# Long tiles' probabilities turned by VectorE and carried through DRAM in the second attention of a four-layer kernel

### Which function is being tuned?

```python
x = x + attn_a(norm(x)); x = x + ffn(norm(x)); x = x + attn_b(norm(x)); x = x + ffn(norm(x))

# attn_b, NH = 16, D_K = 128, D_R = 64, D_V = 128, KV_LORA = 64, Q_LORA = 192
c, cp = x @ W_c, x @ W_cp
q_c, k_c, v = heads(cp @ W_qc), heads(c @ W_kc), heads(c @ W_v)
q_r, k_r = rope(heads(cp @ W_qr)), rope(x @ W_kr)           # k_r is shared by the heads
scores = concat(q_c, q_r) @ concat(k_c, k_r).T / sqrt(D_K + D_R)
probs = softmax(where(causal, scores, -inf))                # 1024 x 1024 for each head
attn = probs @ v + io                                       # io: a small sparse branch
out = attn @ W_o
```

### What does the change do?

Units of a pair now go short and long in turn (tiles 0, 4, 1, 5, 2, 6, 3, 7, with another order for the first and last pair). A short tile's probabilities are turned as before, by TensorE, and all copied by ScalarE. A long tile's are turned by VectorE in 32 by 32 blocks inside SBUF into a staging buffer; one DMA on SyncE's queue writes that to DRAM, and when both heads of the unit are there, four DMAs bring them back so that the 128 keys of a block lie on the partitions. TensorE then reads them as `4 x 32` columns. When a unit is summed comes from a table made ahead, which leaves 13 us for a long unit's way. Two staging buffers take the place of `x`, one buffer of what comes back that of `w_vo`: both are written to DRAM at the start and loaded again at the end, `w_vo` into another place. The rope's swaps move from SyncE's queue to ScalarE's. Some work of the next pair's queries and of the norm goes ahead of the step's maximum or exponential where it followed it. Semaphores of the first attention are used again with their counts going on. The function `attention` goes; its one caller has loops of its own.

```diff
     HALF_AT = (1, 3, 5, 7)
     HALF_AT_0 = (3, 5, 7, 9)
-    SPLIT_AT = (12, 15)
+    SPLIT_AT = (12, 14)
     NORM_AT = (3, 9, 11, 13)
     NORM_AT_LAST = (4, 6, 8, 10)
+    SWAP_AT = (5, 10)
+    SWAP_AT_0 = (7, 12)
     PER = 2 * NT
...
         g, what = self.norm_at(i)
         if what == 0:
             self.parts(dve, self.chain, g)
-        elif what in (2, 3):
+    def dve_before(self, dve, i):
+        g, what = self.norm_at(i)
+        if what in (2, 3):
             self.norm(dve, g, what - 2, 7)
-    def act(self, act, i):
-        if i in (1, 2):
-            self.hi_first(act, i + 1)
+    def act_before(self, act, i):
+        k, s = self.k, self.s
         for m in self.work(i)[0]:
             self.raw(act, m)
-        for h in self.work(i)[1]:
-            self.hi(act, h)
-        k, s = self.k, self.s
         if i == 1:
             act.wait_ge(s("row"), 1)
             act.activation(k.row_all[:, :], k.ps[:, 7, 0:D], ACT.Copy).then_inc(s("row_out"), 1)
         g, what = self.norm_at(i)
         if what == 1:
             self.copy_parts(act, g)
+    def act(self, act, i):
+        if i in (1, 2):
+            self.hi_first(act, i + 1)
+        for h in self.work(i)[1]:
+            self.hi(act, h)
+        k, s = self.k, self.s
         p, at = divmod(i, self.PER)
+        swaps = self.SWAP_AT if p else self.SWAP_AT_0
+        if p + 1 < self.pairs and at in swaps:
+            self.swap(act, 2 * p + 2 + swaps.index(at))
         if p == self.pairs - 1:
-            if at in (2, 3):
-                n = slice(4 * (at - 2), 4 * (at - 1))
+            if at in (5, 6):
+                n = slice(4 * (at - 5), 4 * (at - 4))
                 act.wait_ge(s("scores"), self.PER * p)
-                act.activation(k.wo_hi[:, n, :], k.w_vo[:, n, :], ACT.Copy).then_inc(s("w_hi"), 1)
+                k.w_moved.wait(act, 32)
+                act.activation(k.wo_hi[:, n, :], k.w_vo_back[:, n, :], ACT.Copy).then_inc(s("w_hi"), 1)
             if at in (12, 14):
                 t = (at - 12) // 2
                 act.wait_ge(s("q_prod"), 2 * NH)
...
-    def sync(self, sp):
+    def swap(self, act, h):
         k, s = self.k, self.s
-        for h in range(2, NH):
-            sp.wait_ge(s("q_sin"), 2 * h - 2)
-            self.roped(sp, h - 2)
-            sem = s("q_swap0" if h % 2 == 0 else "q_swap1")
-            sp.dma_start(k.swp[KVL:KVL + 32, h % 2, :], k.qsin[KVL + 32:P, h % 2, :]).then_inc(sem, 16)
-            sp.dma_start(k.swp[KVL + 32:P, h % 2, :], k.qsin[KVL:KVL + 32, h % 2, :]).then_inc(sem, 16)
+        act.wait_ge(s("q_sin"), 2 * h - 2)
+        self.roped(act, h - 2)
+        sem = s("q_swap0" if h % 2 == 0 else "q_swap1")
+        act.dma_start(k.swp[KVL:KVL + 32, h % 2, :], k.qsin[KVL + 32:P, h % 2, :]).then_inc(sem, 16)
+        act.dma_start(k.swp[KVL + 32:P, h % 2, :], k.qsin[KVL:KVL + 32, h % 2, :]).then_inc(sem, 16)
+SEMS = (("consts", 48), ("w_o", 16), ("w_ffn", 32), ("ident", 16), ("w_qkv", 16), ("gamma", 1), ("gamma_out", 1))
+class Resumed:
+    def __init__(self, sem, count):
+        self.sem, self.count = sem, count
+    def inc(self, ins, n):
+        ins.then_inc(self.sem, n)
+    def wait(self, eng, n):
+        eng.wait_ge(self.sem, self.count + n)
+class OrderB:
+    LONG = 4
+    FIRST = (0, 1, 2, 3, 4, 5, 6, 7)
+    MIDDLE = (0, 4, 1, 5, 2, 6, 3, 7)
+    LAST = (7, 6, 0, 5, 1, 4, 2, 3)
+    SLOTS = 3
+    AWAY = 13.0
+    def __init__(self):
+        pairs = NH // 2
+        self.units = [(g, qt) for g in range(pairs)
+                      for qt in (self.FIRST if g == 0 else self.LAST if g == pairs - 1 else self.MIDDLE)]
+        self.steps = [(u, j) for u in range(len(self.units)) for j in range(2)]
+        self.qt_of = [self.units[u][1] for u, _ in self.steps]
+        self.NS = len(self.steps)
+        self.is_long = [qt >= self.LONG for qt in self.qt_of]
+        self.n_ch = [1 if q < 4 else 2 for q in self.qt_of]
+        self.first_ch = [sum(self.n_ch[:i]) for i in range(self.NS + 1)]
+        self.short_before = [sum(not x for x in self.is_long[:i]) for i in range(self.NS + 1)]
+        self.long_before = [sum(self.is_long[:i]) for i in range(self.NS + 1)]
+        self.long_units = [u for u, (_, qt) in enumerate(self.units) if qt >= self.LONG]
+        self.short_units = [u for u, (_, qt) in enumerate(self.units) if qt < self.LONG]
+        now, end = 0.0, []
+        ready = {}
+        self.pv_at = {}
+        late = list(self.long_units)
+        i = 0
+        while len(sum(self.pv_at.values(), [])) < len(self.units):
+            if i < self.NS:
+                now += 0.2 + 0.23 * (self.qt_of[i] + 1)
+                end.append(now)
+                u, j = self.steps[i]
+                if j == 1:
+                    ready[u] = now + self.AWAY
+            if 2 <= i < self.NS + 2 and not self.is_long[i - 2]:
+                now += 0.12 * (self.qt_of[i - 2] + 1)
+            here = [self.steps[i - 4][0]] if self.short_sum(i) else []
+            if late and late[0] in ready and not here and (ready[late[0]] <= now or i >= self.NS + 4):
+                here.append(late.pop(0))
+            for u in here:
+                now += 0.25 * (self.units[u][1] + 1)
+            if here:
+                self.pv_at[i] = here
+            if i < self.NS and i % 16 in (1, 3, 5, 7):
+                now += 1.2
+            i += 1
+        self.rounds = i + 1
+        self.pv_order = sum((self.pv_at[r] for r in sorted(self.pv_at)), [])
+        self.pv_of = {u: n + 1 for n, u in enumerate(self.pv_order)}
+        self.pairs_out = [max(self.pv_of[u] for u, (h, _) in enumerate(self.units) if h <= g) for g in range(pairs)]
+    def short_sum(self, i):
+        return 4 <= i < self.NS + 4 and not self.is_long[i - 4] and self.steps[i - 4][1] == 1
 def attend_b(nc, k, queries):
-    def passes(i, u, j, qt):
-        q = [k.q_hl[:, (u // NT) % 2, j, part, qt * P:(qt + 1) * P] for part in range(2)]
-        return [(q[0], k.k_hi), (q[0], k.k_lo), (q[1], k.k_hi)]
-    attention(nc, k, queries.s, 2, passes, lambda b, h: k.c_tok[:, b, :], KVL, 2, extra=queries)
+    s, od = queries.s, queries.order
+    units, steps, qt_of, first_ch, NS, is_long = od.units, od.steps, od.qt_of, od.first_ch, od.NS, od.is_long
+    SLOTS = od.SLOTS
+    slots_per_short = 2
+    long_at = {u: n for n, u in enumerate(od.long_units)}
+    short_at = {u: n for n, u in enumerate(od.short_units)}
+    def scores_of(i):
+        return k.ps[:, first_ch[i] % 4:first_ch[i] % 4 + od.n_ch[i], :].rearrange("p a b -> p (a b)")[:, 0:(qt_of[i] + 1) * P]
+    def probs_of(i, c0, c1):
+        at = (first_ch[i] % 6) * BANK
+        return k.prob[:, :, :].rearrange("p a b -> p (a b)")[:, at + c0:at + c1]
+    def width(u):
+        return 32 * (units[u][1] + 1)
+    def staged(i):
+        u, _ = steps[i]
+        w = width(u)
+        return k.staged[od.long_before[i] % SLOTS][:, 0:4 * w].rearrange("p (i w) -> p i w", i=4)
+    def away(u):
+        w = width(u)
+        return k.scratch[long_at[u] % 3, :, 0:8 * w]
+    def long_probs(u):
+        return k.pT_long[long_at[u] % 2].rearrange("p (i x) -> p i x", i=4)
+    def freed(eng, i):
+        m = sum(1 for n in range(i) if first_ch[n] < first_ch[i + 1] - 6)
+        if od.short_before[m]:
+            eng.wait_ge(s("turned"), od.short_before[m])
+        if od.long_before[m]:
+            eng.wait_ge(s("blocks"), od.long_before[m])
+    queries.bind(steps, units)
+    with nc.Block() as block:
+        @block.tensor
+        def _(pe):
+            for i in range(od.rounds):
+                if i < NS:
+                    u, j = steps[i]
+                    qt = qt_of[i]
+                    queries.pe(pe, i)
+                    before = sum(1 for m in range(i) if first_ch[m] < first_ch[i + 1] - 4)
+                    if before:
+                        pe.wait_ge(s("exp"), before)
+                    nk = (qt + 1) * P
+                    g = units[u][0]
+                    hi, lo = (k.q_hl[:, g % 2, j, part, qt * P:(qt + 1) * P] for part in range(2))
+                    for c0 in range(0, nk, BANK):
+                        n = min(BANK, nk - c0)
+                        bank = k.ps[:, first_ch[i] % 4 + c0 // BANK, 0:n]
+                        last = c0 + n == nk
+                        pe.matmul(bank, hi, k.k_hi[:, c0:c0 + n], start=True, stop=False)
+                        pe.matmul(bank, hi, k.k_lo[:, c0:c0 + n], start=False, stop=False)
+                        ins = pe.matmul(bank, lo, k.k_hi[:, c0:c0 + n], start=False, stop=not last)
+                        if last:
+                            ins = pe.matmul(bank[:, n - P:n], k.ident_bf[:, :], k.mask_bf[:, :], start=False, stop=True)
+                    ins.then_inc(s("scores"), 1)
+                if 2 <= i < NS + 2 and not is_long[i - 2]:
+                    n = od.short_before[i - 2]
+                    pe.wait_ge(s("exp"), i - 1)
+                    if n >= 2:
```

(131 more changed lines are left out.)

142 lines of the change are left out of this document (removed).

### What does the profiler show before the change?

The page is one execution under the profiler, slowest core; times in us unless marked ns, Lnnn a source line. Parts: engine busy times, 40 slices in busy tenths (PEclk is TensorE's granted clock), DMA queues, the critical chain, the costliest instruction groups (busy, mean ns, idle before and its releaser), DMA issues. The chain is left out here.

```text
span 734.3 us, 13454 instructions
## 1 busy us (share of the span) xinstructions
PE 655.5 (89%) x5004; PEld 468.3 (64%) x5004; DVE 476.0 (65%) x956; ACT 420.2 (57%) x865; POOL 182.8 (25%) x157
## 2 busy tenths in 40 slices
PE   3999889998759879979999999999999998968895
PEld 1655433332647756657777777777777776767775
DVE  5666878893877765644646565656556566457766
ACT  2557756777168831246556564746565565534684
POOL 4001211112043000036261516143352502224300
PEclk9999979999989999969999999999999999998998
DMA  3000120000093020101010100000000100000001
GB/s 129 1 2 2 47 73 2 2 2 1 1 299 124 1 76 16 29 0 29 2 30 1 29 1 17 16 15 16 17 16 1 29 2 1 1 1 0 1 1 58
DMA packets 11836, 20.06 MB, mean 27 GB/s; under 512 B 2684, under 2 KB 9084, under 8 KB 11644
## 3 DMA queue, kind: packets, MB, share of 16 engines
q1 hardware_dynamic: 11356, 18.34, 8.6%
q10 hardware_dynamic: 416, 0.85, 0.3%
HBM read 13.56 MB, written 1.05 MB: 20 GB/s over the span
## 5 line engine op out<-in xcount | busy, mean ns | idle before, releaser
L226 DVE TENSOR_REDUCE nmax<-banks 128x1 f32<-128x256 f32 (+7 forms) x128 | 96.7, 755 | 104.6 <-PE banks L179 104.6
L177 PE MATMUL banks<-k_hl,q_hl 128*128 128x512 f32 (+3 forms) x576 | 137.6, 366 | 6.5 <-DVE q_hl L1966 5.1
L252 ACT ACTIVATE prob_b<-banks,nmax 128x256 f32<-128x256 f32 (+7 forms) x128 | 94.8, 740 | 76.2 <-DVE nmax L226 74.7
L177 PEld LDWEIGHTS banks<-k_hl,q_hl 128*128 128x128 f32 x576 | 96.9, 192 | 35.1 <-issue 15.8
L758 DVE TENSOR_REDUCE nmp<-banks 128x2 f32<-128x1024 f32 (+3 forms) x96 | 87.8, 953 | 19.8 <-PE banks L647 14.1
L188 PE MATMUL banks<-ident,prob_b 128*128 128x128 f32 x576 | 85.4, 275 | 0.3 <-ACT pT_b L244 0.3
L244 ACT ACTIVATE pT_b<-banks 128x512 f32<-128x512 f32 (+2 forms) x96 | 52.0, 542 | 56.0 <-PE banks L188 54.3
L201 PE MATMUL banks<-pT_b,c_tok 128*64 128x128 f32 x1152 | 77.0, 278 | 0.6 <-DVE oT_b L234 0.5
L854 ACT ACTIVATE pT_a<-banks 128x512 f32<-128x512 f32 (+3 forms) x136 | 58.4, 482 | 29.9 <-PE banks L671 29.1
L201 PEld LDWEIGHTS banks<-pT_b,c_tok 128*64 128x64 f32 x1152 | 61.6, 136 | 11.1 <-issue 10.1
L1933 POOL TENSOR_TENSOR qs<-xn,cos 128x512 f32<-128x512 f32 x28 | 35.8, 1278 | 130.7 <-ACT xn L1912 130.1
(11 more groups left out here) (302 smaller groups left out, 1162.0 us busy)
## 6 DMA issues: line engine op xcount, KB each, us to landing
qs<-xn SPq DMA_DIRECT2D x28, 128.0 KB, 2.3
wT<-in_w_heads_turned SPq DMA_DIRECT2D x1, 3072.0 KB
w_ob<-in_L_attn_b_W_o SPq DMA_DIRECT2D x1, 2048.0 KB
xn<-in_w_fc_turned SPq DMA_DIRECT2D x1, 1024.0 KB, 5.4
tok<-in_w_proj_turned SPq DMA_DIRECT2D x1, 1024.0 KB, 9.0
w_idx<-in_L_attn_b_W_idx SPq DMA_DIRECT2D x1, 1024.0 KB, 5.0
out<-x SPq DMA_DIRECT2D x8, 128.0 KB, 1.8
w_qkv<-in_L_attn_a_Wqkv ACTq DMA_DIRECT2D x1, 768.0 KB, 5.6
```

The lines of the kernel that those rows point to most:

```text
L177: ins = pe.matmul(out, q, kk[:, c0:c0 + n], start=(m == 0), stop=(m == len(ps) - 1 and not last))
L226: dve.tensor_reduce(k.nmax[:, qt_of[i], units[u][0] * hu + j:units[u][0] * hu + j + 1], scores_of(i), AX.X, ALU.max, negate=True).then_inc ...
L252: act.activation(probs_of(i, 0, nk), scores_of(i), ACT.Exp, bias=k.nmax[:, qt_of[i], h:h + 1], accum_out=k.den[:, qt_of[i], h:h + 1]).then ...
```

### How long did it take before?

| | us |
|---|---|
| median of 3 runs | 742.96 |
| lowest, highest | 732.69, 743.74 |
| profiled execution, its time | 736.03 |
| its span | 734.3 |
| TensorE busy in the span | 655.5 (89%) |
| VectorE busy | 476.0 (65%) |
| ScalarE busy | 420.2 (57%) |
| GpSimd busy | 182.8 (25%) |

### What was predicted before the run?

TensorE was taken to set the second attention's pace. 743 - 50 (transposes) + 8 (stalls) + 4 (stage end) = 705 us; as the profiled run was nearer 736, it said 702, range 687 to 725.

### What happened to the run time?

The edit cost 3.4% of the run time.

The changed kernel took 762.51 us (759.36 to 765.03, 4 runs) against 739.38 us before in the same call: 1.034 times the time, 95% interval 1.023 to 1.045. It is slower by 3.4%. Its profiled execution spans 762.8 us.

What follows compares the result with a forecast made beforehand.

Steps and rivals of the forecast that it cites:

- 27 MB each way: Second attention, way through DRAM: about 54 MB moved, 27 out and 27 back, near 195 GB/s.
- three quarters: Second attention, DMA engines: with smaller packets, an estimated three quarters of the transfer engines used.
- a round trip of about 10 us fits the 13 us left for it: Long tiles' way through DRAM and back: about 10 us, within the 13 us that the order of the sums leaves.
- the 4 us predicted for the end of the stage: End of the second attention: waiting for the last round trip and the return of x adds 4 us.
- 50 us for the 416 transposes: TensorE, second attention: removing 416 of 576 transposes saves 54 to 62 us by the rows, counted as 50.
- 8 us for new pauses: TensorE, second attention: new stalls, with scores, maximum and exponential chained through four banks, add 8 us.
- TensorE's work alone sets the time: Second attention: TensorE, busy 248.87 of 260 us, sets the pace; time leaves only as its work leaves.
- 65 predicted: VectorE, second attention: 64 passes turning long tiles in 32 by 32 blocks cost about 65 us.
- no bound: VectorE, second attention: some 208 us of work in about 275, fuller but not what limits the time.
- The way to a slower kernel that was named: Second attention: small packets at half rate, 13 us of transfers per long pair, sums wait, about 840 us; slower 0.08.
- 760 if only part shows: Whole kernel: 760 us if only part of the delay from half-rate packets shows, instead of about 840.

### Why was the prediction wrong?

It said 702 us, faster; measured were 762.5 against 739.4.

**The main cause: the volume sent through DRAM.** Long tiles' probabilities go out and back, 27 MB each way as predicted, with the DMA engines 0.71 busy, also as predicted ("three quarters"). With every DMA and every wait kept but half the packets moved, the kernel took 730.3 us and not 762.5. With none of the blocks moved and no wait for them it took 723.2. So the traffic costs about 39 us, and all but 7 of them come with its second half. By stretches, against the kernel without traffic: 9.5 us in the pair of heads after the first (48.9 against 39.4), 9.7 in the four middle pairs together, 16.6 in the last (56.1 against 39.5), the rest in the other two.

**The step that failed first: that a round trip of about 10 us fits the 13 us left for it.** Both numbers were off. In the middle of the stage a tile of eight blocks, from the end of its turn to its sum, took 11.2 to 11.6 us, with TensorE waiting for it each time. And the order left it 10.5 us: that is when its sum began in the kernel with half the packets, where it waited for no data. The 13 us of the order's table run from when the scores are written; maximum, exponential and turn come first, 3.8 us for this tile there (from the start of its maximum at 439.23 us to the turn's end at 443.04). Where long tiles adjoin it was much worse, 17.5 us at the end of the first pair and 18 at the start of the last. The mean load of 0.71 hid this unevenness. Where the last pair starts, a tile of eight blocks goes right after one of its kind, VectorE stood 5.4 us for a staging buffer, and TensorE fell to the half clock (0.50 over 20 us).

**How the traffic reached TensorE in the middle pairs.** By two ways that covered each other. One is direct: sums waited for returning blocks, 3.1 us in the four middle pairs of 20.8 in the whole stage. The other is not: the rope's swap, a DMA between rows of the next pair's queries, landed in 4.3 us and not 2.4, so GpSimd's addition met VectorE's subtraction, which took 2.7 us in three of the four and not 1.23, and TensorE's next sum waited 3.3 us and not 1.9 for the copy behind it. With the sums' wait for data taken away the kernel took 754.4 us, with the addition cut from 1,024 columns to 32 for every second head 759.4, and with both, all traffic left, 745.1; only with both did a middle pair fall from 41.2 us to 38.9, its value without traffic. The Trainium skill (SBUF — State Buffer, "SBUF: two separate sides") has the second of two such operations wait until the first has finished: by that rule a subtraction begun at 438.15 us, with the addition ending at 439.71, would take an estimated 1.6 us longer, and the trace agrees with 2.65 us against 1.23.

**What held the last pair when no sum waited for data.** With both of those taken away it still took 55.0 us. TensorE stood 7.9 us for a value from VectorE, which itself waited 6.0 us for a staging buffer to be written out, and 8.0 us at the end of the stage for the load of `x` back, issued behind the last blocks. In the changed kernel that load landed while the last sum, 3.0 us late for its own blocks, was still under way; so the 4 us predicted for the end of the stage were about right.

**The terms for TensorE.** The prediction took off 50 us for the 416 transposes and added 8 us for new pauses; a slower clock was not in the sum. TensorE's busy time and its pauses in four kernels, over the second attention. The rows are of the windows view, in the order of the table: stretch, length, busy us (instructions) of TensorE, of its weight loads, VectorE, ScalarE and GpSimd, clock, DMA share, GB/s. Pauses are the sum of the waits view, without the first wait for the queries.

```profile
317.00:642.00 325.00, 320.72 (x2633) 247.04 (x2634) 186.57 (x369) 192.58 (x413) 118.64 (x75) 0.98 0.06 13
318.00:619.00 301.00, 275.64 (x2215) 206.80 (x2216) 161.34 (x272) 167.20 (x381) 118.80 (x75) 0.99 0.09 27
316.00:631.00 315.00, 280.34 (x2217) 209.89 (x2218) 212.01 (x336) 170.61 (x381) 118.88 (x75) 0.98 0.09 26
316.00:672.00 356.00, 295.04 (x2209) 222.07 (x2210) 221.54 (x338) 170.96 (x381) 118.64 (x75) 0.92 0.67 176
```

| kernel | time | TensorE busy | its pauses |
|---|---|---|---|
| the new order alone, long tiles still turned by TensorE | 732.6 | 321 | 2 |
| neither TensorE's nor VectorE's turns of long tiles, no traffic | 709.7 | 276 | 24 |
| with VectorE's turns, no traffic | 723.2 | 280 | 33 |
| the changed kernel | 762.5 | 295 | 58 |

The transposes took 45 us of TensorE's time with them, near the 50 predicted. But 22 us of pauses opened in their place, so 23 us were gained. The transposes had filled time in which the chain of scores, maximum and exponential was under way. That TensorE's work alone sets the time stopped being true when it was taken away. The 8 us for new pauses is the term most wrong: against the new order alone they came to 56 us, 31 of them before any traffic.

**VectorE's turns.** Their 64 passes took about 66 us against 65 predicted. VectorE was called no bound, with 208 us of work in 275; but the turns cost 13.5 us (723.2 with them, 709.7 without, neither with traffic). In VectorE's program a turn stands ahead of the maximum or copy that TensorE waits for: TensorE's pauses behind its copies went from 9.4 to 15.8 us.

**The clock** was put at nothing. In the changed kernel the granted clock over the stage was 0.92, and 0.98 without the traffic; TensorE was busy 295 us against 280 for the same instructions. So about 15 of the traffic's 39 us are slower matmuls and 24 are pauses. After a pause of 3.30 us at 442 us the 24 matmuls of a sum took 2.83 us; after pauses of 1.88 us, in the kernel without traffic, they took 1.53. It did not fall after every long one: at 565.73 us a sum of 24 behind a pause of 3.33 took 1.53.

**The order of tiles** was not in the sum; alone it took 4 us off (732.6 against 736.8).

**The way to a slower kernel that was named**, transfers too slow for the sums, was the right one, at "760 if only part shows", and had a chance of only 0.08. That the 760 came so near the 762.5 is luck, as no sum stood behind it and its reason did not hold: the packets did not go at half the rate. The engines moved 183 GB/s at a share of 0.71, 258 GB/s while busy, against 290 before. (Half of 290 would also give 12 us for a long tile's 1.7 MB, not 13.) What was missed is that transfers can be late where they bunch up, well before the engines are full on average.

The sum as measured: 736.8 for the kernel before as timed beside these kernels, less 4 for the order, less 23 for the turns taken from TensorE, plus 13.5 for VectorE's, plus 39 for the traffic: 762.

What stays open: how much of the last pair's length is the adjoining long tiles and how much the waits of the one queue on SyncE for its own writes. Without the loads of `x` and `w_vo` the last pair was still 51.2 us. Neither another order of the first and last pair nor a further staging buffer was tried.

### What carries over to other kernels?

A detour through DRAM is judged by the landing times of everything on the same DMA engines at the worst stretch, not by its mean share: here 0.34 of the engines' time cost 7 us and 0.71 cost 39. The time left for it is counted from the moment the data are ready to leave (here 10.5 us, not 13). An engine that is 100% busy is not the only bound. Take its work away alone first, as an experiment: here that brought 23 us of the 50 that the busy rows promised, before any cost of the replacement. Two waits that come from one cause must be taken away together, or the cause itself halved; one at a time, each hides the other.

### What did the runs show of the hardware?

- With the same DMAs and half the packets, the median time from issue to landing fell from 3.3 to 2.1 us for a write of tile 7's blocks, from 5.2 to 2.9 for a return, and from 4.3 to 3.0 for the swap, which was not changed and sat in another engine's queue. With no blocks moved the swap took 2.4 us.
- VectorE's 32 by 32 turn of fp32 takes 1237 ns for 1,024 columns, within 2% of a maximum over as many.
- A read of fp32 columns as 4 runs of 32 costs TensorE nothing visible: 32 matmuls took 1.97 us, and the 32 of tile 7 took 1.97 us in the kernel before.
